# The second step of the down product on 64-row tiles, one token to an instruction

**Profiler page.** One profiled execution on the slowest core, in us unless ns is written; L12 is line 12 of the kernel. 1 busy time (PEld: TensorE's weight loads), 2 busy tenths in 40 slices (PEclk: granted clock), 3 DMA queues, 4 the chain that ended last, 5 costly groups with the idle time before them and its releaser, 6 DMA issues. The chain is left out here.

```text
span 1400.7 us, 28408 instructions
## 1 busy us (share of the span) xinstructions
PE 1127.8 (81%) x11114; PEld 546.2 (39%) x11138; DVE 899.6 (64%) x1736; ACT 647.2 (46%) x1229; POOL 247.3 (18%) x371
## 2 busy tenths in 40 slices
PE   4888888888888877789777678888888867789776
PEld 2512222222222225575356422333333324575355
DVE  7488788788788425360885687677777525360784
ACT  1106666666666754450531004455655633550532
POOL 5301416416200020002000421222220020002000
PEclk9659999999999998999897857799999989999887
DMA  7100000000000002300000360000000001300001
GB/s 151 31 0 1 9 1 9 8 0 8 1 0 0 1 0 53 72 1 1 0 2 2 107 74 1 9 9 9 9 6 7 10 12 43 81 2 1 1 2 32
DMA packets 95160, 26.85 MB, mean 19 GB/s; under 512 B 68736, under 2 KB 94336, under 8 KB 94656
## 3 DMA queue, kind: packets, MB, share of 16 engines
q1 hardware_dynamic: 93728, 24.79, 9.0%
q10 hardware_dynamic: 1312, 0.43, 0.2%
HBM read 9.48 MB, written 5.24 MB: 11 GB/s over the span
## 5 line engine op out<-in xcount | busy, mean ns | idle before, releaser
L773 ACT ACTIVATE probs<-score 128x512 f32<-128x512 f32 (+3 forms) x896 | 436.4, 553 | 349.5 <-PE score L621 216.6
L803 DVE TENSOR_REDUCE mx<-unit 128x1 f32<-128x1024 f32 x256 | 301.1, 1219 | 35.0 <-PE unit L685 34.5
L685 PE MATMUL unit<-kt,qt_max 56*128 56x512 bf16 (+3 forms) x896 | 252.1, 394 | 67.1 <-DVE mx L803 29.0
L621 PE MATMUL score<-qt,kt 56*128 56x512 bf16 (+3 forms) x896 | 271.6, 370 | 29.1 <-ACT probs L773 23.8
L648 PE MATMUL weighted<-probs,v_aug 128*32 128x512 f32 (+3 forms) x1792 | 227.2, 579 | 11.0 <-ACT ysum L763 7.1
L799 DVE CUSTOM_DVE_ANT_0 masked<-unit,late 128x128 bf16<-128x128 f32 (+7 forms) x256 | 183.7, 755 | 42.1 <-PE unit L685 39.7
L685 PEld LDWEIGHTS unit<-kt,qt_max 56*128 56x128 bf16 x896 | 54.1, 96 | 288.5 <-DVE mx L803 127.5
L621 PEld LDWEIGHTS score<-qt,kt 56*128 56x128 bf16 x896 | 71.2, 94 | 144.2 <-ACT probs L773 108.5
L1276 ACT ACTIVATE diag<-bank 32x512 f32<-32x512 f32 (+1 forms) x96 | 56.8, 592 | 74.7 <-PE bank L1092 68.1
L152 PE MATMUL bank<-A_up_hm,identb 128*128 128x512 bf16 x260 | 67.4, 408 | 20.2 <-PEq L456 10.7
L1251 DVE TENSOR_TENSOR fb<-bank,weight 64x256 f32<-64x256 f32 x128 | 77.3, 604 | 7.6 <-PE bank L961 5.5
(11 more groups left out here) (183 smaller groups left out, 1446.9 us busy)
## 6 DMA issues: line engine op xcount, KB each, us to landing
fa<-hid SPq DMA_DIRECT2D x64, 128.0 KB, 2.9
scratch_qkv<-rows SPq DMA_DIRECT2D x8, 384.0 KB, 4.0
qkv<-scratch_qkv SPq DMA_DIRECT2D x32, 96.0 KB, 3.2
x<-in_L_attn_a_x SPq DMA_DIRECT2D x4, 256.0 KB, 6.4
wd<-in_L_ffn_W_down SPq DMA_DIRECT2D x1, 1024.0 KB, 13.6
router_dn<-router_dn SPq DMA_DIRECT2D x1, 1024.0 KB, 7.0
scratch_y<-y SPq DMA_DIRECT2D x8, 128.0 KB, 4.5
yrows<-scratch_y SPq DMA_DIRECT2D x8, 128.0 KB, 2.1
```

Source lines behind the costliest of these rows:

```text
L621: ins = nc.tensor.matmul(score[u % 3][:, off:BANK], kt[par][rows, g // 2, kb * P:kb * P + P], qt[par][rows, g // 2, qh * BANK + off:(qh + ...
L685: ins = nc.tensor.matmul(ubuf[:, h:end], qt_max[rows, pair, t * P:t * P + P], kt[par_prep][rows, pair, h:end], start=True, stop=True)
L773: nc.scalar.activation(probs[:, u % NP, off:BANK], score[u % 3][:, off:BANK], ACT.Exp, scale=scale).then_inc(probs_ready, 1)
L803: nc.vector.reduce_max(mx[:, pair, t, g:g + 1], ubuf[:, 0:width], AXX).then_inc(unit_done, 1)
```

**Timings so far.**

| | before |
|---|---|
| time, median of 3 runs | 1390.9 us (1387.84 to 1391.36) |
| profiled execution, its own time | 1402.45 us |
| its span | 1400.7 us, 28408 instructions |
| mean granted TensorE clock | 0.907 of full speed |
| TensorE matmul busy | 1127.8 us (81%), 11114 instructions |
| TensorE weight load busy | 546.2 us (39%), 11138 instructions |
| VectorE busy | 899.6 us (64%), 1736 instructions |
| ScalarE busy | 647.2 us (46%), 1229 instructions |

**Reference program.**

```python
def kmoe(x_flat, W_router, A, B, scale, bias, d_in1, d_in2, d_out1, d_out2, top_k):   # top_k = 2 of 64 experts
    logits = x_flat @ W_router.T
    vals, idx = jax.lax.top_k(logits, top_k)
    probs = jax.nn.softmax(vals, axis=-1)
    xs = x_flat.reshape(-1, d_in1, d_in2)
    Y = jnp.einsum('nkoi,nij,nkpj->nkop', A[idx], xs, B[idx])
    out = jnp.einsum('nkop,nk->nop', Y, probs).reshape(-1, d_out1 * d_out2)
    return out * scale + bias

h = kmoe(x_flat, W_up, A_up, B_up, scale_up, bias_up, 32, 32, 64, 64, 2)
h = jax.nn.gelu(h, approximate=False)
y = kmoe(h, W_down, A_down, B_down, scale_down, bias_down, 64, 64, 32, 32, 2)   # 64 x 64 in, 32 x 32 out
```

**Patch.** The multiplication of two tokens over 128 rows and 64 columns becomes two multiplications over 64 rows and 32 columns, each reading its own half of the partitions of `fb` and `diag` and writing its own group of 32 partitions of the bank. `diag` keeps its layout and its zeros, which are no longer read. The outputs' partition group now holds d and the half of the list stands in columns, so `yt`, `back` and the final store follow: each back job now yields four single tiles four apart, and the store has sixteen transfers of one tile in place of eight of two.

```diff
-            yt = tok[:].rearrange("p n i -> p (n i)").rearrange("p (d n o) -> p d n o", d=2, o=D1)
+            yt = tok[:].rearrange("p n i -> p (n i)").rearrange("p (c n o) -> p c n o", c=2, o=D1)
...
                 for x in range(4):
                     m2 = 4 * j + x
                     for half in range(2):
-                        w = 2 * half + m2 % 2
-                        out = b[32 * w:32 * w + 32, :].rearrange("p (d n o) -> p d n o", d=2, n=8)[:, :, (m2 // 2) % 8, :]
                         for k in range(2):
                             pair = h * P + (half * 32 + m2) * 2 + k
-                            ins = nc.tensor.matmul(out, fb[:, pair * D1:(pair + 1) * D1],
-                                                   diag[:, j % 2, (x * 4 + half * 2 + k) * 64:(x * 4 + half * 2 + k + 1) * 64],
-                                                   start=k == 0, stop=k == 1)
+                            for d in range(2):
+                                w = 2 * d + m2 % 2
+                                out = b[32 * w:32 * w + 32, :].rearrange("p (c n o) -> p c n o", c=2, n=8)[:, half, (m2 // 2) % 8, :]
+                                rows = slice(64 * d, 64 * d + 64)
+                                at = (x * 4 + half * 2 + k) * 64 + D1 * d
+                                ins = nc.tensor.matmul(out, fb[rows, pair * D1:(pair + 1) * D1],
+                                                       diag[rows, j % 2, at:at + D1], start=k == 0, stop=k == 1)
...
                     elif kind == "back":
-                        half, gh = job[1] // 2, job[1] % 2
-
-                        xv = self.x[:].rearrange("p (c q g d) e -> p c g q d e", c=2, q=2, g=2)[:, half, gh]
-                        ins = nc.vector.tensor_tensor(xv, b[:].rearrange("p (q d e) -> p q d e", q=2, d=2), xv, ALU.add)
+                        d, gh = job[1] // 2, job[1] % 2
+
+                        xv = self.x[:].rearrange("p (c q g d) e -> p g d q c e", c=2, q=2, g=2)[:, gh, d]
+                        ins = nc.vector.tensor_tensor(xv, b[:].rearrange("p (q c e) -> p q c e", q=2, c=2), xv, ALU.add)
...
                     for w in range(4):
                         emptied(sp, ("back", w))
-                        for q2 in range(2):
-                            at = 8 * (w // 2) + 4 * q2 + 2 * (w % 2)
-                            sp.dma_start(out_rows[:, at:at + 2, :], self.x[:, at:at + 2, :]).then_inc(stored, 16)
-                    sp.wait_ge(stored, 8 * 16)
+                        d, gh = w // 2, w % 2
+                        for at in range(2 * gh + d, TILES, 4):
+                            sp.dma_start(out_rows[:, at, :], self.x[:, at, :]).then_inc(stored, 16)
+                    sp.wait_ge(stored, 16 * 16)
```

More of the change, by code:

```diff
@@ L1116, in _ @@
                         for q2 in range(2):
-                            for d in range(2):
-                                v = yt[:, d, q2 * NT:(q2 + 1) * NT, :].rearrange("p n (r c) -> p (n r) c", c=4)
+                            for half in range(2):
+                                v = yt[:, half, q2 * NT:(q2 + 1) * NT, :].rearrange("p n (r c) -> p (n r) c", c=4)
                                 for c4 in range(4):
-                                    at = (2 * q2 + d) * P + c4 * D1
+                                    at = (2 * q2 + half) * P + c4 * D1
                                     ins = nc.tensor.transpose(b[:, at:at + D1], v[rows, :, c4], self.ident[rows, rows])
@@ L1258, in _ @@
                         at = 16 * job[1] + 8 * job[2]
-                        for d in range(2):
+                        for half in range(2):
                             bias = self.bias_dn[:].unsqueeze(1).broadcast_to([P, 8, D1])
-                            ins = nc.vector.scalar_tensor_tensor(out=yt[:, d, at:at + 8, :],
-                                                                 in0=b[:, d * 256:(d + 1) * 256].rearrange("p (n o) -> p n o", n=8),
+                            ins = nc.vector.scalar_tensor_tensor(out=yt[:, half, at:at + 8, :],
+                                                                 in0=b[:, half * 256:(half + 1) * 256].rearrange("p (n o) -> p n o", n=8),
                                                                  scalar=self.scale_dn[:], in1=bias, op0=ALU.mult,
```

**Outcome.** Run time went up by 1.3%.

The first measurement gave 1416.2 us for the changed kernel, the median of four runs (1408.82 to 1418.13), against 1391.1 us before (four runs): a ratio of 1.0132, 95% interval 1.0076 to 1.0188. The second ratio has the narrower interval; the two intervals overlap from 1.0076 to 1.0100. The kernel is slower in both.

A forecast was written before the change was run, and what follows sets the result against it. It took TensorE, limited by issue and weight load, to bound the down products' second halves. Blocks +7.8, first halves +1 and stores +1.5 gave about +10 us, 1401 us, lowered for partial overlap to 1399.5, range 1391.5 to 1405.

The forecast's parts named there:

- Where it acts: Second half of each layer's down product, bound by TensorE; first halves mostly on VectorE, leaking perhaps +1 us.
- The cost of a block: Second-step blocks of the down product: 32 more instructions at 15 ns, 0.49 us a block, +7.8 us over sixteen.
- The store: Final output: sixteen single-tile transfers in place of eight pairs, about +2 us at most, +1.5 in the sum.
- The strongest counter-case: Second-step blocks: row halves side by side, pitch about 8 ns, block stays 0.62 us, end 1392 us; no separate chance.
- the partial overlap of the halves: Second-step blocks: the two row halves might overlap in part, making the total somewhat less than 1401 us.
- The sum: Whole kernel: 7.8 us for blocks, 1 for first halves, 1.5 for stores, about +10 us, 1401 us; predicted 1399.5.

The follow-up runs named there:

- The second ratio: The changed kernel measured again, unaltered, against more runs of the kernel before: 1399.4 us against 1393.8 us, ratio 1.0067 (1.0034 to 1.0100).

**Why the prediction was right in its direction and by luck in its sum, and missed the first measurement.**

**The main cause.** The change makes the kernel about 9 us slower (ratio 1.0067, 1.0034 to 1.0100, twelve runs), first of all because the second step of the down product has twice as many instructions, and TensorE there is limited by instructions and, at 32 columns, not by columns or rows. A block of 64 takes 0.87 us where 32 took 0.62: about 4 us over the sixteen blocks. Pauses between instructions, which came with the doubling, add about 2 us, net of the waits for ScalarE that they cover or that the longer blocks shorten, and the store in sixteen transfers 1.9. With the same doubling over all 128 rows, the zeros still read, the pitch (the time from one instruction to the next) was 11.8 ns against 11.9, the pauses stood after the same instructions, and the kernel took 1402.1 us. With half the columns left out the pitch was still 11.6 ns.

**Where it acts** was right. The prediction put the cost in the second half of each down product, where the chain alternates between the two kinds of TensorE blocks, and put the first halves down as covered by VectorE but for 1 us. In the profiles the second halves grew by 3.4 and 2.7 us and the first halves changed by +0.6 and -0.2.

**The cost of a block was mis-sized.** The prediction read the 15 ns between the old instructions as a floor for any instruction and counted 32 more at 15 ns, 0.49 us a block, 7.8 us in all. Measured: 11.9 ns, 0.25 us a block, 16 x 0.25 = 4.0 us. The old 15 ns still held some cost of 64 columns; a block of another form with 128 columns, at 26 ns, could have suggested that, as a straight line through the two gives an estimate of about 10 ns at 32 columns. The Trainium skill, "TensorEngine Tiling (Array Packing)", section "Instruction Overhead", warns against taking the tiling from a dimension that is already small, since each matmul on TRN2 has an overhead of about 60 cycles. The trace agrees that 16 columns and 32 cost the same (11.6 and 11.9 ns), but at a pitch of about 12 ns, not at the 25 ns that 60 cycles at the full 2.4 GHz give as an estimate.

**A term was missing.** Pauses of 0.25 to 1.3 us in the middle of blocks, in which TensorE waits for nothing that the trace names, did not stand in the prediction. The first layer's second half has three, 0.67 + 0.57 + 0.87 = 2.1 us. With them its account comes out: 8 x 0.25 for the blocks, plus 2.1, less 0.77 us that the last block used to wait for ScalarE and now does not, is 3.3 us of the 3.4. It is a rough account, since the block with the first pause took 0.90 us longer than the others and not only the 0.67 of idle time, while the first block took no longer than before. It was luck that this missing term made up for much of the oversized one.

What the pauses are is inferred, not shown by taking them away. Where they occur they stand after the same instructions in every kernel with the doubled step; two neighbours lie 255 matmul records apart and two 128, and in another trace, with half the columns, four follow each other after 128, 127 and 128. With a weight load each, 128 is exactly 256 instructions and 255 close to two times 256. The instruction queue moved eight packets more, 87 for 79, for 2048 more instructions of TensorE, 256 a packet. Before, 128 matmuls of the alternating blocks filled about 128/48 x 1.64 = 4.4 us and no pause showed; now they fill 128/80 x 1.9 = 3.0 us, so that a next packet would have less time to arrive. The first of the three pauses was 0.67 to 0.87 us where the first two blocks ran at full pace, 0.25 us in a trace whose first block was slower (1.38 us for 64 instructions), and absent in two traces whose first two blocks were (1.38 and 1.27 us, 1.38 and 1.13 us), which fits. The Trainium skill, "Runtime: NRT & Kernel Launch", section "Instruction fetch mechanics", says that each engine refills its instructions in 16 KiB blocks of 256, and that the slower issue hides this. The spacing in the trace agrees with the 256; if these pauses are that refill, it was not hidden here.

**The store** was forecast at about 1.5 us, at most 2; it cost 1.9. Sixteen issues of 0.43 us follow one another for 7.0 us where eight took 4.7, though each carries half as much. With four transfers of four tiles the same layout ended in 9.9 us from the first transpose, as the old store did in 10.0, where sixteen took 11.9.

**The strongest counter-case,** that the two row halves load and stream side by side at 8 ns, did not come: 64 rows and 128 rows have the same pitch, 11.9 and 11.8 ns. Nor did the partial overlap of the halves, for which the sum of 1401 us was lowered to 1399.5.

**The sum, and the step that failed.** Forecast was a rise of 8.6 us to 1399.5 us; the stages that the change touches show 8.4 us. The second measurement has 9.3 us by its ratio and a median of 1399.4, but the medians of that measurement lie only 5.6 us apart, so the match to 0.1 us is chance. The first measurement, 1416.2 us, lay above the upper bound of 1405. Beside the mis-sized block, the step that failed there is a term that the prediction put at nothing without a reason: it added the cost of the changed stages to the median of three runs that lay within 3.5 us, as if the other stages took the same time in every run. They do not. Thirty-five later runs of the old kernel spread from 1384.3 to 1409.25 us, and causal attention, which the change does not touch, took 390.6 us at a granted clock of 0.84 of full speed and 377.6 us at 0.90. The first four runs of the changed kernel had a mean clock of 0.897 to 0.906 of full speed, twelve later ones a median of 0.916. By the line through the old kernel's own times and clocks (an estimate), the old kernel would have taken about 1405 us at the clocks of those four, 11 us more than its median; the change stands on top of that with some 10 us, and with some 9 in the later runs. That the change itself brought the lower clock was the rival. It fell: with the change in the first layer alone the kernel took 1397.7 us (ratio 1.0007, 0.9963 to 1.0051) and causal attention behind it 385.0 us, less than before, and with the change in both layers and the store in four transfers causal attention took 378.2 us. Why four runs in a row were granted less clock stays open.

**What to carry to other kernels.**

Before splitting a matmul to spare it zeros, take the pitch of the present instructions and of a form with fewer or more columns: where halving the columns does not halve the pitch, the split costs instructions, and, as here, dropping the zeros need not buy anything. Count also what a changed layout does to the number of transfers at the very end, where each issue stands on the path. And when a kernel's time spreads by 1%, compare the stages that the change touches in two traces, and the clock that each run was granted, before believing a total from a few runs.

**What the runs showed of the hardware that was not expected.**

Tiles of 64 x 32 and of 128 x 32 run at the same pitch, 11.9 and 11.8 ns for 32 columns, so leaving half of the array's rows out of an instruction freed no time here. TensorE can stand still for 0.25 to 1.3 us in the middle of a run of small matmuls with no wait shown. And the same causal attention took between 377.6 us at a granted clock of 0.90 and 390.6 us at 0.84, a spread larger than all that the change cost.
